# Row maximum over 48 keys for each half of 16 queries, in place of 64 keys for all 32, with keys and queries laid down by halves

## The chip, the cores and the metric

One Trainium2 chip; the kernel runs on one of its cores. The metric is the device time of one execution in microseconds (us), from the first to the last instruction. Of the kernel before, three runs are given.

## The reference

One transformer layer on 16 sequences of 512 tokens, width 128, in float32: attention, then a mixture of experts, each with a layer norm ahead and a residual behind.

```python
# attention: 16 heads of 8, 4 key/value heads, a window of 32 tokens
q, k = rope(rms_norm(x @ Wq.T)) * q_gain, rope(rms_norm(x @ Wk.T))
mask = (pos[:, None] >= pos[None, :]) & (pos[:, None] - pos[None, :] < 32)
att = softmax(where(mask, q @ k.T / sqrt(8), lowest))      # each kv head serves 4 heads
y = pair_mix(att @ v)                                      # 2x2 mix of neighbouring heads
x = x + y @ Wo.T
# experts: top 2 of 8, gates with a jitter threshold
x = x + sum_e gate_e * (silu(n @ w_gate[e].T) * (n @ w_up[e].T)) @ w_down[e].T
```

Since the window is 32 tokens, a query needs 32 keys: its own and the 31 before it.

## The kernel before

The 8192 tokens are 64 blocks of 128 (four blocks a sequence), and a block is four chunks of 32 tokens. A chunk's queries need the keys of their own chunk and of the chunk before it, 64 keys in all, of which each query's mask leaves at most 32.

The attention stage is a software pipeline. A pass `s` runs one step of each stage, each on another block: block `s - 5` is normalised, `s - 6` projected, `s - 7` rotated, `s - 8` transposed, `s - 9` scored, and so on to `s - 13`, which is multiplied with the values, and `s - 27`, which is scattered to the experts. Each engine has its passes written out in order, and semaphores tie the engines together. The order of an engine's instructions within a pass is the order of the code.

Of each block:

- VectorE transposes `tq` in squares of 32x32 into `qk` (L1011): columns 0 to 128 hold the queries (four heads `j` of 32 queries), 128 to 256 the keys of the chunk itself, one group of 32 columns per kv head `g`, zero outside that head's rows.
- SyncE copies these keys, shifted down one chunk, into columns 256 to 384 (L320; L322 takes the first chunk's from the block before, except in the first block of a sequence). TensorE's scores wait for both (`kp_in`).
- TensorE (`attend`) puts masks into the four PSUM banks `chb` by a product with identities (`eyes` and `masks`, L633), adds for block `a = s - 9` the scores with a query on each partition ("near scores", L637), and for block `b = s - 11` the transposed scores, keys on partitions, less the maximum (L641, L646).
- VectorE takes the maximum of block `s - 10` (`largest`, L946; two instructions, each over two banks). TensorE turns it (L691), ScalarE copies it to `stm` (L490), and two passes later it is taken off the transposed scores.
- ScalarE takes the exponential (L429) into `pT`; TensorE multiplies it with the values `vext` (`weigh_values`, L592). The values have columns of ones, which give the softmax sums.

The values go to a DRAM tensor once a sequence (L313) and come back one pass later in another order, in four loads of `vext`, one per kv head, each over 32 partitions (L330). They stand in SyncE's order between the shifted keys of one block and the next:

```python
sp.wait_ge(tr_ok, t + 1)      # keys of block t are transposed
sp.dma_start(...)             # L320, L322: its shifted keys
...
for g in range(KV):           # once a sequence, L330
    sp.dma_start(vext[g * WIN:(g + 1) * WIN, ...], src[:, :, :, g * HD:(g + 1) * HD]).then_inc(v_in, 16)
```

After them, at the end of the pass or the start of the next, come a piece of the expert weights (L300, L302) or a fill (L350) while there are any, and the load of the `x` of a later sequence (L292). `weigh_values` of a sequence's first block, two passes after the loads are issued, waits for all of them (`v_in`) besides the exponential (`exp_ok`); it then makes 56 matmul instructions, of any other block 64. A float32 matmul is two instructions.

From pass 77 on, the expert stage takes over (weights of one expert at a time, blocks of 128 rows), with the last steps of the first stage in between.

Of the kernel before, what the change touches and what calls it, by code (L numbers as in the profile page):

```python
# [8 lines left out]
BF16 = mybir.dt.bfloat16  # L9
# [6 lines left out]
P = 128  # L16
# [3 lines left out]
WIN = 32  # L20
CH = P // WIN
TPS = SEQ // P
NT = SEQS * TPS
TOK = SEQS * SEQ
QF, KF = HEADS * HD, KV * HD
RF = QF + KF
# [33 lines left out]
MEM = 8  # L60
# [82 lines left out]
def kernel_body(nc, x, w_proj, rope, gain, wo_self, wo_pair, mix_self, mix_pair, w_router,  # L143
                w_gu, w_dn, ident_in, eyes_in, masks_in, selg_in, tri_in, region_in, cells_in, out):
# [7 lines left out]
    with ExitStack() as ctx:  # L152
# [16 lines left out]
        eyes, masks = sb("eyes", [P, P], BF16), sb("masks", [P, 3, 4 * P], BF16)  # L169
        selg, selr = sb("selg", [P, P]), sb("selr", [P, P], F32R)  # L170
        tri = sb("tri", [P, 2, P], BF16)
# [96 lines left out]
        for_mask = ((eyes, eyes_in), (masks, masks_in), (selg, selg_in))  # L268
# [21 lines left out]
        def _(sp):  # L290
# [13 lines left out]
            def step(s):  # L304
# [12 lines left out]
                if t is not None:  # L317
                    r = t % 8
                    sp.wait_ge(tr_ok, t + 1)
                    sp.dma_start(qk[WIN:P, r, 2 * P:3 * P], qk[0:P - WIN, r, P:2 * P]).then_inc(kp_in[r], 16)  # L320
                    if t % TPS:
                        sp.dma_start(qk[0:WIN, r, 2 * P:3 * P], qk[P - WIN:P, r - 1, P:2 * P]).then_inc(kp_in[r], 16)  # L322

                q = group(s, L_XT + 2)
                if q is not None:
# [89 lines left out]
        def _(act):  # L415
# [15 lines left out]
            def step(s):  # L431
# [122 lines left out]
        def _(pe):  # L554
# [21 lines left out]
            def weigh_values(t):  # L576
# [3 lines left out]
                pe.wait_ge(v_in, (t // TPS + 1) * KV * 16)  # L580
# [35 lines left out]
            def attend(s):  # L616
# [9 lines left out]
                lo, hi = 0 if a is not None else 2 * P, 4 * P if b is not None else 2 * P  # L626
                for c in range(CH):
                    form = 0
                    if c == 0 and a is not None and a % TPS == 0:
                        form = 1  # L630
                    if c == 0 and b is not None and b % TPS == 0:
                        form = 2
                    last = nc.tensor.matmul(chb[:, c, lo:hi], eyes[rows[c], :], masks[rows[c], form, lo:hi],  # L633
                                            start=True, stop=False, skip_group_check=True)
                if a is not None:
                    for c in range(CH):
                        last = nc.tensor.matmul(chb[:, c, 0:2 * P], qk[rows[c], a % 8, 0:P], qk[rows[c], a % 8, P:3 * P],  # L637
                                                start=False, stop=(b is None), skip_group_check=True)
                if b is not None:
# [4 lines left out]
                    for half in range(2):  # L644
                        for c in range(CH):
                            last = nc.tensor.matmul(chb[:, c, (2 + half) * P:(3 + half) * P],  # L646
                                                    qk[rows[c], b % 8, (1 + half) * P:(2 + half) * P],
                                                    qk[rows[c], b % 8, 0:P],
# [124 lines left out]
        def _(dve):  # L773
# [170 lines left out]
            def largest(t, pair):  # L944
                src = chb[:, 2 * pair:2 * pair + 2, 0:2 * P].rearrange("p c (h g k) -> p c g h k", h=2, g=KV)
# [3 lines left out]
            def step(s):  # L949
# [523 lines left out]
```

## Time and profile before

| | |
|---|---|
| median of 3 runs | 549.37 us (543.51, 549.37, 550.72) |
| the profiled execution | span and own time 543.5 us, mean granted TensorE clock 0.969 |
| busy over the span | TensorE 477.4 us (88%), weight loads 420.7 (77%), VectorE 427.7 (79%), ScalarE 369.7 (68%), GpSimd 346.8 (64%) |
| attention stage | to about 280 us |
| expert stage | the rest |

A busy share is an average over two stages with different limits. TensorE's matmuls overlap, so their busy time is that of their union. In the rows, PE is TensorE, PEld its weight loads, DVE VectorE, ACT ScalarE, POOL GpSimd and SP SyncE; a q behind the name is the engine's queue of instructions that issue DMAs. `out<-in` names what an instruction writes and reads, `xN` how many are merged in a row. "[0.50 <-ACT pT L429]" is idle time of the engine ahead of the row and what the profile names as its end; where a wait is for several semaphores and the one named had long been given, it was another.

### The profile page before, as it was taken

The numbers are of one execution on the slowest core, as the hardware profiler recorded it, in microseconds if no ns is written. First come the engines' busy times: TensorE is split into PE (matmuls) and PEld (weight loads), VectorE is DVE, ScalarE is ACT, GpSimd is POOL, SyncE is SP. The second block draws the span as 40 slices with busy tenths as digits, with TensorE's granted clock in tenths as the row PEclk, the third lists the DMA queues.
The fourth block names the chain that finished last, engine by engine and source line by source line (L and its number), as shares of the span: only waits on it lengthen the run. The fifth ranks groups of instructions, "written<-read, shape, count | busy, mean of one in ns | idle before, by whom it ended". The sixth has DMA issues, their size and how long they took to land. (4 is left out here: it accounts for less than half of the span.)

```text
span 543.5 us, 25617 instructions
## 1 busy us (share of the span) xinstructions
PE 477.4 (88%) x8607; PEld 420.7 (77%) x8607; DVE 427.7 (79%) x1702; ACT 369.7 (68%) x1170; POOL 346.8 (64%) x536
## 2 busy tenths in 40 slices
PE   3788989898899889999886889798999999999990
PEld 1466777777677777777764789796999999999990
DVE  5778899999989999999999465965666666666664
ACT  4456877777677777778654887575677777777760
POOL 3333334787767877778864757875466776674674
PEclk9989999999999999999998599999999999999996
DMA  8223334344323322322232234354565565565553
GB/s 241 60 78 87 81 76 95 75 110 91 90 55 78 79 57 50 66 55 63 61 86 66 73 100 137 87 138 134 152 166 162 140 173 157 154 174 141 155 148 100
DMA packets 126319, 58.31 MB, mean 107 GB/s; under 512 B 54000, under 2 KB 121712, under 8 KB 126192
## 3 DMA queue, kind: packets, MB, share of 16 engines
q1 hardware_dynamic: 117424, 38.99, 28.7%
q0 software_dynamic: 8192, 16.79, 11.2%
q8 instruction: 73, 1.20, 0.9%
q10 hardware_dynamic: 576, 0.88, 0.5%
q14 instruction: 54, 0.44, 0.3%
HBM read 28.11 MB, written 24.58 MB: 97 GB/s over the span
## 5 line engine op out<-in xcount | busy, mean ns | idle before, releaser
L1307 POOL DMA_INDIRECT expert_in<-xn,slot_r x128 | 127.1, 993 | 67.6 <-DVE slot_r L929 42.4
L1369 POOL DMA_INDIRECT ga<-expert_out,row_all x128 | 122.7, 959 | 66.2 <-issue 39.7
L734 PE MATMUL chb<-xbT,wcur 128*128 128x128 f32 x1144 | 153.9, 278 | 0.0
L734 PEld LDWEIGHTS chb<-xbT,wcur 128*128 128x128 f32 x1144 | 141.9, 195 | 0.0
L429 ACT ACTIVATE pT<-chb 128x512 f32<-128x512 f32 x128 | 76.6, 599 | 71.8 <-PE chb L646 46.2
L1260 DVE TENSOR_TENSOR hT<-sil,chb 128x256 f32<-128x256 f32 x143 | 60.1, 420 | 75.2 <-ACT sil L519 73.5
L536 ACT COPY wcur<-wgu 128x512 f32 x143 | 89.9, 629 | 6.1 <-issue 5.8
L519 ACT ACTIVATE sil<-chb 128x256 f32<-128x256 f32 x143 | 54.9, 384 | 56.7 <-PE chb L734 51.1
L946 DVE TENSOR_REDUCE mx<-chb 128x8 f32<-128x512 f32 x128 | 85.6, 677 | 5.1 <-PE chb L646 4.8
L592 PEld LDWEIGHTS pv<-vext,pT 128*32 128x32 f32 x3968 | 44.5, 110 | 21.5 <-issue 12.8
L592 PE MATMUL pv<-vext,pT 128*32 128x36 f32 x3968 | 53.1, 202 | 8.5 <-ACT pT L429 6.0
L1333 POOL TENSOR_TENSOR tq<-t,rr 128x128 f32<-128x128 f32 x64 | 27.0, 422 | 44.5 <-issue 40.1
L759 PE MATMUL pp<-wdn,hT 128*128 x288 | 46.4, 284 | 3.3 <-DVE yb L1267 2.7
L668 PE MATMUL pp<-wp,xyT 128*128 128x192 f32 x128 | 40.1, 397 | 5.5 <-ACT xyT L442 2.4
L759 PE MATMUL pv<-wdn,hT 128*128 x284 | 43.8, 277 | 1.3 <-DVE yb L1267 1.1
L751 PE MATMUL tp<-ident,xb 128*128 128x128 f32 x143 | 40.3, 282 | 4.1 <-DMA xb<-expert_in 2.6
L759 PEld LDWEIGHTS pp<-wdn,hT 128*128 128x128 f32 x288 | 38.2, 193 | 6.2 <-issue 5.5
L637 PE MATMUL chb<-qk 32*128 32x256 f32 x512 | 41.2, 394 | 0.0
L646 PE MATMUL chb<-qk 32*128 32x128 f32 x1024 | 40.8, 275 | 0.0
L524 ACT COPY xbT<-tp 128x128 f32<-128x128 f32 x143 | 37.2, 260 | 3.6 <-PE tp L751 3.5
L759 PEld LDWEIGHTS pv<-wdn,hT 128*128 128x128 f32 x284 | 37.3, 191 | 2.2 <-issue 1.9
L442 ACT COPY xyT<-tp 128x384 f32<-128x384 f32 (+2 forms) x78 | 32.5, 416 | 8.2 <-PE tp L572 4.3
(141 smaller groups left out, 1022.5 us busy)
## 6 DMA issues: line engine op xcount, KB each, us to landing
xb<-expert_in SPq DMA_DIRECT2D x143, 64.0 KB
expert_out<-yb SPq DMA_DIRECT2D x71, 128.0 KB
xa<-x SPq DMA_DIRECT2D x16, 256.0 KB, 3.5
out<-oo SPq DMA_DIRECT2D x31, 128.0 KB
qk<-qk SPq DMA_DIRECT2D x64, 48.0 KB
wgu<-w_gu SPq DMA_DIRECT2D x16, 128.0 KB
expert_in<-xn,slot_r POOLq DMA_INDIRECT x128
ga<-expert_out,row_all POOLq DMA_INDIRECT x128
```

Source lines behind the costliest of these rows:

```text
L429: nc.scalar.activation(pT[:, t % 4, two, :], chb[:, two, 2 * P:4 * P], ACT.Exp).then_inc(exp_ok, 1)
L519: nc.scalar.activation(sil[:, b % 2, :], chb[:, b % 4, 0:FF], ACT.Silu).then_inc(sil_ok, 1)
L536: nc.scalar.copy(wcur[:, b % 3, :], wgu[:, e, :]).then_inc(wcur_ok, 1)
L592: last = nc.tensor.matmul(pv[row:row + WIN, col:col + VX], pT[:, t % 4, c, at:at + WIN], values, start=(half == 0), stop=(half == 1 or first),
L637: last = nc.tensor.matmul(chb[:, c, 0:2 * P], qk[rows[c], a % 8, 0:P], qk[rows[c], a % 8, P:3 * P], start=False, stop=(b is None), skip_gr ...
L646: last = nc.tensor.matmul(chb[:, c, (2 + half) * P:(3 + half) * P], qk[rows[c], b % 8, (1 + half) * P:(2 + half) * P], qk[rows[c], b % 8, ...
L734: last = nc.tensor.matmul(chb[:, b % 4, n * P:(n + 1) * P], wcur[:, b % 3, n * P:(n + 1) * P], xbT[:, b % 4, :], start=True, stop=True)
L759: last = nc.tensor.matmul(dn_ps[b % 2][:, 0:DIM], hT[:, b % 4, k * P:(k + 1) * P], wdn[:, e, k, :], start=(k == 0), stop=(k == 1))
L946: nc.vector.tensor_reduce(mx[:, t % 4, 2 * pair:2 * pair + 2, 0:KV], src, AX.XY, ALU.max, negate=True).then_inc(max_ok, 1)
L1260: nc.vector.tensor_tensor(hT[:, b % 4, :], sil[:, b % 2, :], chb[:, b % 4, FF:2 * FF], ALU.mult).then_inc(hT_ok, 1)
L1307: nc.gpsimd.indirect_dma_start(xs_dram, bass.IndirectOffsetOnAxis(ap=slot_r[:, q % 4, 2 * v + k:2 * v + k + 1], axis=0), xn2[:, t % 16, :] ...
L1369: nc.gpsimd.indirect_dma_start(ga[:, t % 8, j, :], None, ys_dram[0:blocks * P, :], bass.IndirectOffsetOnAxis(ap=row_all[:, t, j:j + 1], ax ...
```

## The change

A chunk's 32 queries are taken as two halves of 16. The first half needs the 16 keys of the previous chunk's first half and all after them up to its own half: 48 keys, and so does the second half, shifted by 16. To make these 48 keys neighbours, queries, keys and values are laid down half by half (half, head, 16) in place of (head, 32), and the shifted keys now stand ahead of the chunk's own keys. In detail:

- `largest` reads 2x192 elements a partition and not 2x256.
- `attend` sets the masks of block `b` with 4 matmuls of 256 columns and those of `a` with 8 of 192 columns, one for each chunk and half, on 32 rows by 64 columns of the array; near scores are 8 matmuls of 192 columns of the same shape. Before, 4 masks of 512 and 4 near scores of 256, on 32 rows by 128 columns. The transposed scores are as many as before and read the queries through a rearranged pattern.
- VectorE's transpose and ScalarE's copy of the maxima write in another order; element counts stay.
- The loads of `vext` become eight, one for each half and kv head, over 16 partitions each. Bytes and pieces of 32 bytes in all stay the same.
- The ones in `vext` come from a new constant `owner`, in one copy after the mask constants have landed, in place of four fills; GpSimd's loop starts after it. The masks have two forms and not three.

```diff
+HALF = WIN // 2
+SEG, NEAR = KV * HALF, 3 * KV * HALF
+A_Q, A_PREV, A_CUR = 0, P, 2 * P
...
-                    for g in range(KV):
-                        sp.dma_start(vext[g * WIN:(g + 1) * WIN, q % 2 * TPS:(q % 2 + 1) * TPS, :,
-                                          g * HD:(g + 1) * HD],
-                                     src[:, :, :, g * HD:(g + 1) * HD]).then_inc(v_in, 16)
+                    for h, g in ((h, g) for h in range(2) for g in range(KV)):
+                        at = h * SEG + g * HALF
+                        sp.dma_start(vext[at:at + HALF, q % 2 * TPS:(q % 2 + 1) * TPS, :, g * HD:(g + 1) * HD],
+                                     src[h * HALF:(h + 1) * HALF, :, :, g * HD:(g + 1) * HD]).then_inc(v_in, 16)
...
-                    nc.scalar.copy(stm[:, t % 4, :], tp[:, TX:TX + P]).then_inc(stm_ok, 1)
+                    nc.scalar.copy(stm[:, t % 4, :].rearrange("p (j h q) -> p h j q", h=2, q=HALF),
+                                   tp[:, TX:TX + P].rearrange("p (h j q) -> p h j q", h=2, q=HALF)).then_inc(stm_ok, 1)
...
-                lo, hi = 0 if a is not None else 2 * P, 4 * P if b is not None else 2 * P
-                for c in range(CH):
...
-                    last = nc.tensor.matmul(chb[:, c, lo:hi], eyes[rows[c], :], masks[rows[c], form, lo:hi],
-                                            start=True, stop=False, skip_group_check=True)
+                halves = [(c, h, slice(h * SEG, (h + 1) * SEG)) for c in range(CH) for h in range(2)]
+                if b is not None:
+                    for c in range(CH):
+                        form = 1 if c == 0 and b % TPS == 0 else 0
+                        last = nc.tensor.matmul(chb[:, c, 2 * P:4 * P], eyes[rows[c], :], masks[rows[c], form, 2 * P:4 * P],
+                                                start=True, stop=False, skip_group_check=True)
                 if a is not None:
-                    for c in range(CH):
-                        last = nc.tensor.matmul(chb[:, c, 0:2 * P], qk[rows[c], a % 8, 0:P], qk[rows[c], a % 8, P:3 * P],
-                                                start=False, stop=(b is None), skip_group_check=True)
+                    for c, h, own in halves:
+                        form = 1 if c == 0 and a % TPS == 0 else 0
+                        nc.tensor.matmul(chb[own, c, 0:NEAR], eyes[rows[c], own], masks[rows[c], form, h * SEG:h * SEG + NEAR],
+                                         start=(b is None), stop=False, tile_position=(c * WIN, h * SEG),
+                                         skip_group_check=True)
+                    for c, h, own in halves:
+                        at = A_PREV + h * SEG
+                        last = nc.tensor.matmul(chb[own, c, 0:NEAR], qk[rows[c], a % 8, A_Q + h * SEG:A_Q + (h + 1) * SEG],
+                                                qk[rows[c], a % 8, at:at + NEAR],
+                                                start=False, stop=(b is None), tile_position=(c * WIN, h * SEG),
+                                                skip_group_check=True)
...
-                src = chb[:, 2 * pair:2 * pair + 2, 0:2 * P].rearrange("p c (h g k) -> p c g h k", h=2, g=KV)
+                src = chb[:, 2 * pair:2 * pair + 2, 0:NEAR].rearrange("p c (n g k) -> p c g n k", n=3, g=KV)
...
-                    nc.vector.transpose(qk[:, t % 8, 0:2 * P], tq[:, t % 4, 0:2 * P]).then_inc(tr_ok, 1)
+                    turned = qk[:, t % 8, :].rearrange("p (a z) -> p a z", a=3)[:, 0:3:2, :]
+                    nc.vector.transpose(turned.rearrange("p a (h i q) -> p a i h q", h=2, q=HALF),
+                                        tq[:, t % 4, 0:2 * P].rearrange("p (a i h q) -> p a i h q", a=2, h=2, q=HALF))\
+                      .then_inc(tr_ok, 1)
...
-            for g in range(KV):
-                nc.gpsimd.memset(vext[g * WIN:(g + 1) * WIN, :, :, KF + g], 1.0).then_inc(c_mem, 1)
-            nc.gpsimd.memset(qk[0:WIN, :, 2 * P:3 * P], 0.0).then_inc(c_mem, 1)
+            pool.wait_ge(c_mask, len(for_mask) * 16)
+            nc.gpsimd.tensor_copy(vext[:, :, :, KF:].rearrange("p t c g -> p (t c) g"),
+                                  owner[:, :].unsqueeze(1).to_broadcast([P, 8 * CH, KV])).then_inc(c_mem, 1)
+            nc.gpsimd.memset(qk[0:WIN, :, A_PREV:A_PREV + P], 0.0).then_inc(c_mem, 1)
```

## Rows read from the trace of the kernel before

**Rows 1.** The page's forty slices of 13.6 us, busy tenths.

```profile
PE   3788989898899889999886889798999999999990
...
DVE  5778899999989999999999465965666666666664
```

**Rows 2.** Busy time and instructions in a stretch; then clock, DMA share, GB/s.

```profile
60.00:255.00 195.00, 177.68 (x4838) 146.57 (x4838) 187.37 (x832) 145.41 (x518) 136.84 (x261) 0.99 0.33 76
```

**Rows 3.** Groups by line and shape, 60 to 255 us: busy, mean ns, idle before.

```profile
L946 DVE TENSOR_REDUCE mx<-chb 128x8 f32<-128x512 f32 x92 | 62.0, 676 | 1.2 <-PE chb L646 1.0 <-issue 0.2
...
L592 PEld LDWEIGHTS pv<-vext,pT 128*32 128x32 f32 x2848 | 32.1, 110 | 16.1 <-issue 10.0 <-ACT pT L429 5.6
...
L1053 DVE TENSOR_REDUCE ss<-sq 128x20 f32<-128x160 f32 x46 | 13.6, 296 | 0.0
```

**Rows 4.** Timeline of TensorE (start, length): masks of blocks 8 and 60.

```profile
47.90 0.40 PE L633 MATMUL chb<-masks,eyes 32*128 32x512 bf16 x4 [0.62 <-ACT stm L490]
...
265.58 0.39 PE L633 MATMUL chb<-masks,eyes 32*128 32x512 bf16 x4
```

**Rows 5.** Timeline of SyncE's queue, 104 to 111 us.

```profile
104.41 0.51 SPq L320 DMA_DIRECT2D qk<-qk  x1
...
105.66 3.43 SPq L330 DMA_DIRECT2D vext<-v_rows  x4
...
110.14 0.52 SPq L320 DMA_DIRECT2D qk<-qk  x1
```

**Rows 6.** Timeline of VectorE, 103 to 122 us: transposes and a maximum.

```profile
103.96 0.42 DVE L1011 STREAM_TRANSPOSE qk<-tq 128x256 f32<-128x256 f32 x1
...
108.42 0.45 DVE L1011 STREAM_TRANSPOSE qk<-tq 128x256 f32<-128x256 f32 x1 [0.17 <-POOL tq L1336]
...
115.43 0.69 DVE L946 TENSOR_REDUCE mx<-chb 128x8 f32<-128x512 f32 x1 [0.18 <-issue]
...
117.31 0.43 DVE L1011 STREAM_TRANSPOSE qk<-tq 128x256 f32<-128x256 f32 x1
...
121.25 0.42 DVE L1011 STREAM_TRANSPOSE qk<-tq 128x256 f32<-128x256 f32 x1
```

**Rows 7.** Timeline of TensorE, 111 to 118 us.

```profile
111.06 0.73 PE L592 MATMUL pv<-vext,pT 128*32 128x36 f32 x56 [0.50 <-ACT pT L429]
...
113.49 0.40 PE L633 MATMUL chb<-masks,eyes 32*128 32x512 bf16 x4 [0.63 <-ACT stm L490]
...
114.81 0.33 PE L566 MATMUL tp<-ident,xh 128*128 128x128 f32 x1
...
117.27 0.39 PE L633 MATMUL chb<-masks,eyes 32*128 32x512 bf16 x4
```

**Rows 8.** Timeline of ScalarE, 107 us: the second exponential of block 20.

```profile
107.07 0.61 ACT L429 ACTIVATE pT<-chb 128x512 f32<-128x512 f32 x1
```

**Rows 9.** Timeline of TensorE, 145 to 153 us.

```profile
145.38 0.73 PE L592 MATMUL pv<-vext,pT 128*32 128x36 f32 x56 [1.33 <-issue]
...
147.81 0.62 PE L633 MATMUL chb<-masks,eyes 32*128 32x512 bf16 x4 [0.62 <-ACT stm L490]
...
152.93 0.39 PE L633 MATMUL chb<-masks,eyes 32*128 32x512 bf16 x4
```

**Rows 10.** SyncE's issues by line: shortest, median and longest in ns.

```profile
L330 SPq DMA_DIRECT2D vext<-v_rows x64: 484/496/2087, 23.5 to 276.5; - x64
...
L274 SPq DMA_DIRECT2D mixs<-mix_self x1: 432/432/432, 4.3 to 4.3; - x1
```

**Rows 11.** Timeline of TensorE in one pass, 203 to 205 us.

```profile
203.56 0.39 PE L633 MATMUL chb<-masks,eyes 32*128 32x512 bf16 x4
...
204.03 0.47 PE L641 MATMUL chb<-stm,selr 32*128 32x256 f32 x4
```

**Rows 12.** Busy time by stretch, columns as in rows 2.

```profile
147.50:151.00 3.50, 3.19 (x35) 2.60 (x35) 2.35 (x12) 0.69 (x2) 3.14 (x6) 0.52 0.38 94
```

**Rows 13.** Timeline of GpSimd: its first sum in the loop.

```profile
10.10 0.35 POOL L1317 TENSOR_TENSOR t<-t 128x80 f32<-128x80 f32 x1 [6.49 <-DVE t L1038]
```

More of the change, by code:

```diff
@@ L59 @@
 C_FIRST = 36
-MEM = 8
+MEM = 5
 S_MOE = NT + L_PV
@@ L143, in kernel_body @@
 def kernel_body(nc, x, w_proj, rope, gain, wo_self, wo_pair, mix_self, mix_pair, w_router,
-                w_gu, w_dn, ident_in, eyes_in, masks_in, selg_in, tri_in, region_in, cells_in, out):
+                w_gu, w_dn, ident_in, eyes_in, masks_in, selg_in, owner_in, tri_in, region_in, cells_in, out):
     xs_dram = nc.dram_tensor("expert_in", (BASE * P, DIM), F32, kind="Internal").ap()
@@ L168, in kernel_body @@
         ident = sb("ident", [P, P])
-        eyes, masks = sb("eyes", [P, P], BF16), sb("masks", [P, 3, 4 * P], BF16)
+        eyes, masks = sb("eyes", [P, P], BF16), sb("masks", [P, 2, 4 * P], BF16)
         selg, selr = sb("selg", [P, P]), sb("selr", [P, P], F32R)
+        owner = sb("owner", [P, KV])
         tri = sb("tri", [P, 2, P], BF16)
@@ L267, in kernel_body @@
         for_rope = ((tab, rope), (gn, gain))
-        for_mask = ((eyes, eyes_in), (masks, masks_in), (selg, selg_in))
+        for_mask = ((eyes, eyes_in), (masks, masks_in), (selg, selg_in), (owner, owner_in))
         for_out = ((wos, wo_self), (wop, wo_pair), (mixs, mix_self), (mixp, mix_pair))
@@ L643, in attend @@
                                          start=False, stop=False, skip_group_check=True)
-                    for half in range(2):
+                    for half, at in enumerate((A_CUR, A_PREV)):
                         for c in range(CH):
                             last = nc.tensor.matmul(chb[:, c, (2 + half) * P:(3 + half) * P],
-                                                    qk[rows[c], b % 8, (1 + half) * P:(2 + half) * P],
-                                                    qk[rows[c], b % 8, 0:P],
+                                                    qk[rows[c], b % 8, at:at + P],
+                                                    qk[rows[c], b % 8, A_Q:A_Q + P]
+                                                    .rearrange("p (h j q) -> p j h q", h=2, q=HALF),
                                                     start=False, stop=(half == 1), skip_group_check=True)
@@ L1432, in _constants @@
     forms = []
-    for prev_s, prev_t in ((old, old.T), (none, old.T), (old, none)):
-        forms.append(np.concatenate([np.tile(m, (1, 4)) for m in (cur, prev_s, cur.T, prev_t)], 1))
-    selg = np.zeros((CH, WIN, KV, WIN))
+    for prev in (old, none):
+        near = [m[:, n * HALF:(n + 1) * HALF] for m in (prev, cur) for n in range(2)]
+        forms.append(np.concatenate([np.tile(m, (1, 4)) for m in (*near, cur.T, prev.T)], 1))
+    eye = np.eye(WIN).reshape(WIN, 2, 1, HALF)
+    selg = np.zeros((CH, WIN, 2, KV, HALF))
+    owner = np.zeros((2, KV, HALF, KV))
     for g in range(KV):
-        selg[:, g, g] = 1
+        selg[:, g, :, g] = 1
+        owner[:, g, :, g] = 1
     cell_e = np.tile(np.arange(EXP), GROUPS[1][1])
@@ L1447, in _constants @@
         "ident_in": np.eye(P, dtype=f),
-        "eyes_in": np.tile(np.eye(WIN), (CH, 4)).astype(bfloat16),
+        "eyes_in": np.tile(np.tile(eye, (1, 1, 4, 1)).reshape(WIN, P), (CH, 1)).astype(bfloat16),
         "masks_in": np.tile(np.stack(forms, 1), (CH, 1, 1)).astype(bfloat16),
         "selg_in": selg.reshape(P, P).astype(f),
+        "owner_in": owner.reshape(P, KV).astype(f),
         "tri_in": np.stack([np.triu(np.ones((P, P)), 1), np.ones((P, P))], 1).astype(bfloat16),
```

11 lines of the change are left out of this document (3 added, 8 removed).

## The prediction

> **What bounds the kernel now.** I read the slices first: up to about 280 us VectorE is at 9 tenths in nearly every slice and TensorE at 8 or 9; after that TensorE alone is full [rows 1]. The change touches only the first stage (attention), so only that stage can gain or lose. Between 60 and 255 us VectorE works 187.37 of 195 us and TensorE 177.68 [rows 2]. Read alone, this says: VectorE is the bound, and the row maximum is its largest group, 62.0 us in 92 instructions of 676 ns [rows 3]. That is what the change makes smaller.
>
> A second look asks how one sequence of four blocks gets its length. The mask matmuls of the first block of a sequence start at 47.90 us and, thirteen sequences later, at 265.58 [rows 4], so a sequence takes 16.74 us. In this, VectorE works 187.37/195 x 16.74 = 16.1 us and TensorE 15.3 [rows 2]. TensorE's 1.5 us of idle time are not spread out: much of it sits in the one pass in which a new sequence of values is first used.
>
> There SyncE's queue comes in. Once a sequence it issues, one after another, the shifted keys of the sequence's last block (104.41), four loads of vext (from 105.66, 3.43 us for the four, with a hiccup in it), a piece of expert weights, a load of x, and only then, at 110.14, the shifted keys of the next block [rows 5]. The transpose that releases the issue at 104.41 ended at 103.96 + 0.42 = 104.38; the one for 110.14 ended at 108.42 + 0.45 = 108.87 [rows 6], so these keys leave 1.27 us late: the queue was busy. TensorE then waits twice. Its first product with the new values starts at 111.06 after 0.50 us of idle time [rows 7], 1.97 us after the last vext issue ended (105.66 + 3.43 = 109.09). The view names ScalarE's exponential as releaser; the exponential that this block needs ended at 107.07 + 0.61 = 107.68 [rows 8], so it is the other semaphore of that wait, the landing of vext. The masks at 113.49 wait 0.63 us more [rows 7], put down to a copy that serves a later block; the keys issued at 110.14 are what is left. The wait for vext comes again, 1.33 us at 145.38 [rows 9]. So there is a loop per sequence. Its first part runs from the transpose's end over SyncE's queue and the landings to the masks, 104.38 to 113.49, 9.1 us. Its second part runs over maxima and transposes of two passes on VectorE to the next such transpose's end, 113.49 to 121.25 + 0.42 = 121.67, 8.2 us [rows 6, 7]. The queue is what is late in the first part, VectorE in the second.
>
> **The change part by part.** *Maximum.* It reads 384 instead of 512 elements per instruction. From 676 ns for 512 elements and 296 ns for the 160 of the sum of squares [rows 3] an element costs 1.08 ns, so 128 fewer are 138 ns; two instructions a block give 0.27 us, 1.1 us a sequence, 17 us over 64 blocks if VectorE alone set the time. Runs of 16 instead of 32 keys are not in the trace; they could cost from nothing to the whole 138 ns. I take nothing, since the present rearranged read is already at the rate of the other.
>
> *Loads of vext.* Four become eight, each over 16 partitions instead of 32. A load of 0.5 KB, one number a partition, takes SyncE 432 ns, a vext load 496 [rows 10]: the cost goes by instruction, hardly by content. So four more are 4 x 0.5 = 2.0 us (1.7 by the smaller row; nothing if the cost halved with the content). Nothing hides them: behind them in the queue stand the weight piece, the x load and the next shifted keys, and TensorE waits both for the last of the eight and for those keys, already late now. The first part of the loop grows by 2.0 us. After the last issue the smaller loads might land sooner than 1.97 us; I take no gain, 1.0 us as the far end.
>
> *Second part of the loop.* With TensorE 2 us later, VectorE has no backlog when the scores come: they take 113.49 to 114.81 = 1.32 us [rows 7]; the first maximum to the transpose's end 115.43 to 117.31 + 0.43 = 2.31 us, less 0.27; then one pass, on TensorE 113.49 to 117.27 = 3.78 us, on VectorE 121.25 - 117.31 = 3.94, less 0.27 = 3.67 [rows 6, 7]. With 0.1 between engines, 1.32 + 0.1 + 2.04 + 3.78 = 7.2 against 8.2: 0.9 us back. Of it I leave 0.1 to TensorE's new order below. Net, a sequence is 2.0 - 0.8 = 1.2 us longer; over the 15 sequences after the first, 18 us.
>
> *TensorE.* Masks are 4 matmuls of 512 columns side by side, near scores 4 of 256 in two instructions each: 1024 columns in a row, 203.56 to 204.03 = 0.47 us [rows 11]. Now there are 4 masks of 256 columns, 8 of 192, and 8 near scores of 192 on half the output columns. If the halves run side by side too, 256 + 192 + 384 = 832 columns, 0.38 us, a gain of 0.09; if they queue, 1408 columns, 0.65 us, a loss of 0.18. The trace has no half-width tiles. I take a loss of 0.1, nearer to queueing, because the switch of tile shape comes on top. When TensorE goes from whole-width work to the 32-column tiles of the values, the weight loads sit idle ("issue") 10.0 us in 46 blocks, 0.22 us a time [rows 3]. The new order goes from 32x128 to 32x64 tiles and back inside the scores, two more switches a block; no row shows these, so 0 to 0.44 us.
> The Trainium skill (TensorEngine Tiling (Array Packing), Key Properties) states that a change of tiling mode drains TensorE, which speaks against this change. By it the upper end would be the one to take, and the sum would be near that of the third rival.
>
> *Clock.* A long idle time in one pass has a second price. After 1.33 us at 145.38 and a wait before the masks at 147.81 [rows 9] the granted clock over 147.5 to 151 was 0.52 [rows 12], mostly the lower of its levels (1.2 and 2.4 GHz), and the pass from these masks to the next, at 152.93, took 5.12 us [rows 9] instead of 3.78. The idle time per sequence, 1.5 us now, becomes some 2.6 us, mostly in one pass. I take such a fall in 4 of 15 sequences at 1.2 us: 5 us; the ends are 0 and 15 times.
>
> *The rest.* GpSimd now waits for the mask constants, one load more than before, ahead of a copy and a fill. It was idle 6.49 us before its first sum at 10.10 [rows 13], which hides much of it; one more load ahead is 0.4 us, and I take that, from 0 to 1. VectorE's transpose writes, and ScalarE's copy of the maxima moves, in pieces of 16: the same element counts, on engines that then have idle time; nothing, up to 0.2 us a pass.
>
> Sum: 18 + 5 + 0.4 = 23 us on the 543.5 us of the profiled execution, which is also the lowest of the three runs. Put on their median, 549.4 + 23 = **572 us**.
>
> **The rivals.** (1) *Faster.* The issue cost follows content, eight small loads take SyncE as long as four large ones, and VectorE's 1.1 us a sequence come through, held back a little by TensorE's 15.3 us: 0.8 us x 16 = 13 us, 536 us. It needs issues of about 0.25 us; the load of one number a partition [rows 10] speaks against it. (2) *No change.* The queue is longer, but the smaller loads land 1.0 us sooner: net 0.2 us x 15, 552 us. For it: 1.97 us lie behind the last issue. Against: the shifted keys, themselves late, are delayed regardless. (3) *Slower still.* Both new switches cost the 0.22 us of rows 3. One pass and one set of scores per sequence lie on the loop, 1.5 x 0.44 = 0.66 us, 10 us over 15 sequences, and the clock falls in most, 8 us more: 572 + 18 = 590 us. It decides from the point where TensorE rather than the queue is late. (4) *The maximum gets no shorter* (short runs): the second part gives back 0.4 instead of 0.8, 6 us more, 578 us.
>
> **How the numbers follow.** Forecast, with or without (4), 0.62, of which 0.04 lies under 2%; (1) 0.12, (2) 0.16, (3) 0.10. Two per cent, 11 us, is about what a measurement of this kernel tells from no change. So faster 0.12, same 0.16 + 0.04 = 0.20, slower 0.58 + 0.10 = 0.68. The range leaves out (1) and about half of (3): it begins at 547, below (2) by some of the runs' spread, and ends at 588.
>
> **What would show it.** Right: eight vext issues of about 0.5 us in a row; the shifted keys after them some 3 us later than their transpose; idle time of about 2 us before the first product of a sequence; masks of first blocks 17.5 to 18.5 us apart; VectorE's busy share in the stage down by some ten points; maxima near 540 ns. Wrong: issues well under 0.43 us, or a sequence of under 16.7 us. If first products wait no longer than now but every pass is longer by the same amount, the cause is the tile shapes, not the queue.

## The result: 7 per cent slower

The changed kernel takes 587.94 us (median of 6 runs, 582.37 to 591.96) against 548.31 for the kernel before (543.51 to 550.72): ratio 1.0712, 95% interval 1.0660 to 1.0764. Its profiled execution took 586.62 us, span 584.8. The loss is 41.3 us of span, and it lies in the attention stage: the first product of the last block (63) starts at 331.65 us in place of 290.46, 41.2 us later, and what follows it takes as long as before. Times are medians of all runs of a kernel, while each ratio here and below leaves out slow runs (over 1.5% above that kernel's fastest) and is taken against runs of the kernel before made beside it, so a ratio need not be that of two medians.

The page's slices of the kernel after (14.6 us each): TensorE, VectorE, granted clock of TensorE.

```profile
PE   3897799888988898899897879979799999999991
DVE  5676578877887886789788865596466676666664
PEclk9997899988897977889799758999999999999997
```

VectorE's nines [rows 1] are gone, but nothing took their place as a full engine: TensorE is no fuller than before and its clock has holes. The same stretch as rows 2, and three pieces around one sequence's start (busy time and instructions of TensorE, its weight loads, VectorE, ScalarE, GpSimd; clock; DMA share; GB/s), kernel after:

```profile
60.00:255.00 195.00, 171.84 (x4715) 128.93 (x4711) 152.84 (x694) 123.19 (x437) 112.13 (x217) 0.89 0.30 67
245.00:247.00 2.00, 1.03 (x56) 1.06 (x56) 0.03 (x1) 0.54 (x3) 1.80 (x4) 0.65 0.28 82
247.00:253.00 6.00, 6.00 (x119) 4.32 (x114) 4.12 (x19) 1.99 (x6) 4.31 (x8) 0.55 0.24 62
253.00:258.00 5.00, 5.00 (x165) 4.05 (x156) 4.57 (x21) 4.37 (x18) 2.29 (x5) 1.00 0.12 30
```

VectorE fell from 187.37 to 152.84 us of 195 [rows 2], 18 points of share. Of these 34.5 us some 28.5 are that fewer blocks fall in the stretch (39 in place of 46); the rest is less than what the shorter maximum takes off, 78 x 124 ns = 9.7 us. The mean clock fell from 0.99 to 0.89. The groups of the stretch by line and shape, for the maximum and TensorE's products with the values:

```profile
L957 DVE TENSOR_REDUCE mx<-chb 128x8 f32<-128x384 f32 x78 | 43.0, 552 | 10.0 <-PE chb L656 9.2
L597 PE MATMUL pv<-vext,pT 128*32 128x36 f32 x2416 | 36.4, 210 | 19.4 <-issue 9.4 <-ACT pT L433 9.3
...
L635 PE MATMUL chb<-masks,eyes 32*128 32x256 bf16 x156 | 11.9, 295 | 3.4 <-DMA qk<-qk 2.7 <-ACT stm L494 0.6
```

The maximum does what it was meant to: 552 ns in place of 676 [rows 3]. VectorE now waits 10.0 us for scores where it waited 1.2, and TensorE stands idle 19.4 us before products with values. The same two TensorE lines of the kernel before stood at 6.5 and 6.4, in this view of it, which rows 3 left out:

```profile
L592 PE MATMUL pv<-vext,pT 128*32 128x36 f32 x2848 | 38.6, 201 | 6.5 <-ACT pT L429 4.1 <-issue 1.8
L633 PE MATMUL chb<-masks,eyes 32*128 32x512 bf16 x184 | 18.6, 388 | 6.4 <-DMA qk<-qk 3.9 <-ACT stm L490 1.7 <-issue 0.4
```

One sequence's start, kernel after. First SyncE's queue, to be read against rows 5; then TensorE, against rows 7 and 9:

```profile
237.29 0.51 SPq L324 DMA_DIRECT2D qk<-qk  x1
...
238.53 4.71 SPq L335 DMA_DIRECT2D vext<-v_rows  x8
243.29 5.12 SPq L324 DMA_DIRECT2D qk<-qk  x2
```

```profile
245.97 1.19 PE L597 MATMUL pv<-vext,pT 128*32 128x36 f32 x56 [2.11 <-issue]
...
249.09 0.40 PE L635 MATMUL chb<-masks,eyes 32*128 32x256 bf16 x4
...
254.44 0.29 PE L635 MATMUL chb<-masks,eyes 32*128 32x256 bf16 x4
```

The eight issues end at 243.24, TensorE's first product comes 2.73 us after that with 2.11 us of idle time ahead of it, and then the clock is at 0.55 while TensorE works 6.00 of 6.00 us. What ends the idle time is the landing of vext: in 14 of the first 15 sequences the product starts 0.09 us after the last landing that the trace has for vext, though the view names an exponential or nothing ("issue"). This sequence's landing is a late one; the mean from the last issue to the product is 1.67 us. From the product to the masks take 3.12 us, from masks to masks 5.35. The next sequence kept its clock and does the same work, with as many instructions, in 1.94 and 4.01 us (TensorE, kernel after; ahead and behind, for the rate, the masks of blocks 8 and 60):

```profile
49.12 0.40 PE L635 MATMUL chb<-masks,eyes 32*128 32x256 bf16 x4 [0.86 <-DMA qk<-qk]
...
265.99 0.93 PE L597 MATMUL pv<-vext,pT 128*32 128x36 f32 x56 [1.40 <-ACT pT L433]
...
267.93 0.29 PE L635 MATMUL chb<-masks,eyes 32*128 32x256 bf16 x4
...
271.94 0.29 PE L635 MATMUL chb<-masks,eyes 32*128 32x256 bf16 x4
...
305.22 0.29 PE L635 MATMUL chb<-masks,eyes 32*128 32x256 bf16 x4
```

Masks of block 8 to masks of block 60 are 256.1 us, 19.7 a sequence against 16.74 [rows 4].

For the experiments each profiled execution is cut the same way, from rows of these timelines: T is the end of the transpose of a sequence's last block on VectorE; the first part goes from T to the masks that open the next sequence, the second from there to the next T. Means over the 15 sequences after the first, in us, and the ratio to the kernel before:

| kernel | ratio (95%) | last vext issue ends | first product | first part | second part | sequence | clock, 60 to 255 |
|---|---|---|---|---|---|---|---|
| before | 1 | T+3.99 | T+6.17 | 8.45 | 8.30 | 16.75 | 0.99 |
| after | 1.0712 (1.0660-1.0764) | T+6.55 | T+8.22 | 10.81 | 8.60 | 19.41 | 0.89 |
| e1, eight loads alone | 1.0627 (1.0557-1.0697) | T+6.36 | T+8.08 | 10.54 | 8.43 | 18.97 | 0.92 |
| e3, short maximum alone | 0.9933 (0.9899-0.9967) | T+4.08 | T+6.40 | 8.63 | 7.93 | 16.56 | 0.99 |
| e5, half tiles alone | 1.0109 (1.0025-1.0193) | T+4.15 | T+6.88 | 9.07 | 8.42 | 17.49 | 1.00 |
| e2, half of the loads earlier | 1.0211 (1.0157-1.0264) | T+4.83 | T+6.86 | 9.32 | 8.14 | 17.46 | 0.99 |
| e6, half of the loads by ScalarE | 1.0083 (1.0044-1.0123) | T+4.27 | T+7.46 | 9.53 | 7.99 | 17.51 | 0.98 |
| e4, six fillers | 1.0703 (1.0602-1.0804) | T+6.83 | T+9.06 | 11.33 | 7.95 | 19.28 | 0.97 |

In the kernel after, the sequences fall into two kinds. Six have the clock at full throughout, 17.77 us each (first product at T+7.92, first part 10.07, second 7.70). Nine have it at the lower level for a part, a mean of 0.82 to 0.91 over the sequence, 20.50 us each (T+8.42, 11.31 and 9.19).

### The profile page after: what moved, and what is told of

Same layout as the page of the kernel before. It is cut to its first block, busy times and chain, and to the rows that moved or that the text cites. A ratio compares the mean times of both kernels' runs of the same rounds, so it can differ in the third digit from the quotient of the medians.

```text
span 584.8 us, 27712 instructions
## 1 busy us (share of the span) xinstructions
PE 511.3 (87%) x9623; PEld 428.7 (73%) x9623; DVE 419.9 (72%) x1702; ACT 370.5 (63%) x1170; POOL 344.7 (59%) x533
## 4 chain that ended last, share of the span: by engine, by line
PE 39%; issue 4%; DVE 3%; SPq 2%; ACT 2%; DMA 1%; POOLq 0%; POOL 0%; ACTq 0%; DVEq 0%
PE chb L745 20%; PE pp L770 5%; PE pv L770 5%; PE tp L762 3%; PE pv L597 1%; PE pm L688 1%; ACT pT L433 1%; PE chb L656 1%; PE pm L605 1%; DMA xb<-expert_in 1%; SPq L387 1%; DMA ga<-expert_out,row_all 0%; PE pp L679 0%; SPq L358 0%; SPq L393 0%
## 5 line engine op out<-in xcount | busy, mean ns | idle before, releaser
L597 PE MATMUL pv<-vext,pT 128*32 128x36 f32 x3968 | 59.1, 211 | 28.9 <-ACT pT L433 18.6
L957 DVE TENSOR_REDUCE mx<-chb 128x8 f32<-128x384 f32 x128 | 70.1, 551 | 17.2 <-PE chb L656 15.9
L597 PEld LDWEIGHTS pv<-vext,pT 128*32 128x32 f32 x3968 | 49.5, 119 | 44.1 <-ACT pT L433 25.2
L679 PE MATMUL pp<-wp,xyT 128*128 128x192 f32 x128 | 44.2, 432 | 4.3 <-DVE t L1052 2.4
L656 PE MATMUL chb<-qk 32*128 32x128 f32 x1024 | 44.5, 297 | 0.0
L1052 DVE TENSOR_TENSOR t<-pp,tab 128x320 f32<-128x320 f32 x64 | 31.1, 486 | 13.8 <-ACT vtok L481 13.0
L656 PEld LDWEIGHTS chb<-qk 32*128 32x128 f32 x1024 | 39.6, 212 | 0.0
```

The source lines that it names most:

```text
L597: last = nc.tensor.matmul(pv[row:row + WIN, col:col + VX], pT[:, t % 4, c, at:at + WIN], values, start=(half == 0), stop=(half == 1 or first),
L957: nc.vector.tensor_reduce(mx[:, t % 4, 2 * pair:2 * pair + 2, 0:KV], src, AX.XY, ALU.max, negate=True).then_inc(max_ok, 1)
```

## The experiments

The theory was that SyncE's queue of eight issues makes the loss. The rivals were the narrower tiles of TensorE, the short runs of the maximum, and the clock, which falls after a wait and might cost more than the wait itself.

**e1, the eight loads alone** (kernel before; the rest as it was).

```diff
-                    for g in range(KV):
-                        sp.dma_start(vext[g * WIN:(g + 1) * WIN, q % 2 * TPS:(q % 2 + 1) * TPS, :,
...
+                    for h, g in ((h, g) for h in range(2) for g in range(KV)):
+                        at = g * WIN + h * half
+                        sp.dma_start(vext[at:at + half, q % 2 * TPS:(q % 2 + 1) * TPS, :, g * HD:(g + 1) * HD],
+                                     src[h * half:(h + 1) * half, :, :, g * HD:(g + 1) * HD]).then_inc(v_in, 16)
```

> The kernel before with one thing changed: the four loads of vext per sequence are eight, each over 16 partitions; layout, masks, scores and maximum stay. Queue theory (four more issues on SyncE's queue make each sequence's values and next shifted keys late, TensorE idles, its clock falls): at least as slow as the whole change, since nothing is given back by a shorter maximum: 1.06 to 1.10 of before, 580 to 600 us, the lower clock level in about half of the sequences. Tile-shape theory (the masks and near scores on 32x64 tiles cost TensorE the time): 1.00 to 1.015, since the queue's delay would be covered.

Measured 583.33 us, 1.0627. The split, with neither the short maximum nor the half tiles, gives 6.3 of the 7.1 points. The groups of 60 to 255 us and an example of the queue, e1:

```profile
L593 PE MATMUL pv<-vext,pT 128*32 128x36 f32 x2522 | 35.8, 205 | 25.0 <-ACT pT L430 13.2 <-issue 10.8
L634 PE MATMUL chb<-masks,eyes 32*128 32x512 bf16 x160 | 17.3, 422 | 5.0 <-DMA qk<-qk 4.1 <-ACT stm L491 0.6 <-DVE qk L1012 0.2
```

```profile
102.07 5.06 SPq L332 DMA_DIRECT2D vext<-v_rows  x8
```

25.0 us of idle time ahead of products with values, more than the 19.4 of the kernel after, and eight issues in 5.06 us. Ten of its 15 sequences lost clock. This settles that the rest of the change isn't needed for most of the loss.

**e3, a shorter maximum alone** (kernel before; the maximum leaves out the last 8 of each 32 keys, so 384 elements without any change of layout).

```diff
-                src = chb[:, 2 * pair:2 * pair + 2, 0:2 * P].rearrange("p c (h g k) -> p c g h k", h=2, g=KV)
+                src = chb[:, 2 * pair:2 * pair + 2, 0:2 * P].rearrange("p c (h g k) -> p c g h k", h=2, g=KV)[:, :, :, :, 0:24]
```

> The kernel before with a maximum over 24 of the 32 keys of each chunk (384 elements an instruction and not 512; 8 keys of each chunk are left out of the maximum, so it is not always the true one). It shows what the shorter maximum is worth alone. If VectorE alone sets the time: 17 us less, 531 us. If the loop of a sequence does, of which VectorE has one part: 0.5 to 0.8 us a sequence, 8 to 12 us less, 536 to 540 us. If TensorE or the queue holds all of it: no change, 545 to 549 us.

Measured 545.92 us, 0.9933: a gain of 0.7%, some 3.7 us. Its row, in the same stretch:

```profile
L946 DVE TENSOR_REDUCE mx<-chb 128x8 f32<-128x384 f32 x94 | 51.1, 545 | 3.4 <-PE chb L646 2.8 <-issue 0.4
```

545 ns in runs of 24 keys, 552 in the kernel after in runs of 16: short runs cost nearly nothing, so the rival of the maximum that gets no shorter is out. But 131 ns off each of 128 maxima are 16.8 us of VectorE's time, and 3.7 came through. The first look's reading, that VectorE at 96% of the stretch was the bound, is refuted.

**e5, the half-width tiles alone** (kernel before; near masks and near scores on 32x64 tiles, over the old 256 columns, not 192).

```diff
-                        last = nc.tensor.matmul(chb[:, c, 0:2 * P], qk[rows[c], a % 8, 0:P], qk[rows[c], a % 8, P:3 * P],
...
+                    for c, h, own in halves:
...
+                        nc.tensor.matmul(chb[own, c, 0:2 * P], eyes[rows[c], own], masks[rows[c], form, 0:2 * P],
...
+                    for c, h, own in halves:
+                        last = nc.tensor.matmul(chb[own, c, 0:2 * P], qk[rows[c], a % 8, own], qk[rows[c], a % 8, P:3 * P],
```

> The kernel before, its layout, loads and maximum kept; only the masks and near scores of block a are made as the change makes them, on 32x64 tiles (8 masks and 8 near scores, one for each chunk and half of the output columns, of 256 columns each, more than the 192 of the change), after 4 masks of 256 columns for block b. Queue theory: a pass of TensorE gets 0.2 to 0.35 us longer, of which the path of a sequence feels about one and a half passes: 1.00 to 1.02, 548 to 558 us. Tile-shape theory, with a drain at each switch on every pass: 1.03 or more, over 565 us.

Measured 557.86 us, 1.0109. TensorE's masks to the next transposes in one pass of e5:

```profile
203.82 0.29 PE L631 MATMUL chb<-masks,eyes 32*128 32x256 bf16 x4
204.04 0.32 PE L636 MATMUL chb<-masks,eyes 32*64 32x256 bf16 x8
204.17 0.61 PE L640 MATMUL chb<-qk 32*64 32x256 f32 x16
...
205.48 0.33 PE L566 MATMUL tp<-ident,xh 128*128 128x128 f32 x1
```

1.66 us where the kernel before took 1.32 [rows 7]; with 192 columns, in the kernel after, it is 1.53 in the median. So the tiles cost 0.2 us a pass, real and small. The three parts alone multiply to 1.0627 x 0.9933 x 1.0109 = 1.067, the whole of 1.0712 within its interval, though e5's tiles are wider than those of the change.

**e2, four of the eight loads earlier** (kernel after; the first four are issued ahead of the same pass's shifted keys, the other four behind them).

```diff
+                if q is not None:
...
+                    load_values(halves[:4])
...
                     sp.wait_ge(tr_ok, t + 1)
...
+                    load_values(halves[4:])
```

> The changed kernel with one thing moved: of the eight loads of vext four are issued ahead of the shifted keys of the same pass, where SyncE otherwise waits about 2 us for the transpose, and four stay behind them. Queue theory: the first part of the loop falls back from 10.8 to about 8.4 us, the idle time and the lower clock with it, and the shorter maximum shows: 0.96 to 1.00 of before, 530 to 548 us. Tile-shape theory: it stays slower, 1.05 to 1.07, 575 to 588 us.

Measured 560.33 us, 1.0211. As many loads of the same size, in other places of the queue: 5.0 of the 7.1 points are gone. The groups of e2 in the stretch:

```profile
L605 PE MATMUL pv<-vext,pT 128*32 128x36 f32 x2767 | 40.3, 203 | 3.0 <-issue 2.2
...
L643 PE MATMUL chb<-masks,eyes 32*128 32x256 bf16 x180 | 13.0, 277 | 12.0 <-DMA qk<-qk 8.2 <-ACT stm L502 2.7 <-DVE qk L1031 1.1
```

The wait ahead of the values fell from 19.4 to 3.0 us; in its place the masks wait 12.0 us, most of it for shifted keys, which now stand behind the loads. What is late in the queue has changed, not that it is late.

**e6, four of the eight loads by ScalarE's queue** (kernel after).

```diff
-                    for h, g in ((h, g) for h in range(2) for g in range(KV)):
+                    for h, g in ((0, g) for g in range(KV)):
...
+                    act.wait_ge(v_saved, (q + 1) * 16)
...
+                    for h, g in ((1, g) for g in range(KV)):
...
+                        nc.scalar.dma_start(vext[at:at + HALF, q % 2 * TPS:(q % 2 + 1) * TPS, :, g * HD:(g + 1) * HD],
+                                            src[h * HALF:(h + 1) * HALF, :, :, g * HD:(g + 1) * HD]).then_inc(v_in, 16)
```

> The changed kernel; four of the eight loads of vext are issued from ScalarE's queue at the end of its pass, four stay on SyncE's behind the keys. Queue theory: SyncE's queue is as long as in the kernel before, so the first part of the loop is back at about 8.5 us, the second near 7.8 at full clock (0.2 us a pass lost to tile shapes): 16.3 us a sequence, 537 to 550 us, 0.98 to 1.00 of before. If the four behind the keys took another 0.5 us or more each by landing between the others, or ScalarE becomes late by its 2 us of issues: 555 to 565 us, like the version with four loads ahead.

Measured 555.89 us, 1.0083. The groups of e6:

```profile
L607 PE MATMUL pv<-vext,pT 128*32 128x36 f32 x2728 | 39.0, 202 | 2.8 <-issue 2.0
L689 PE MATMUL pp<-wp,xyT 128*128 128x192 f32 x89 | 26.5, 379 | 9.7 <-ACT xyT L446 9.1 <-issue 0.2
```

Again the wait ahead of the values is gone (2.8 us), and again another takes a part of its place: ScalarE, which issues now as well, is late with the copy ahead of the projection (9.7 us).

**e7, the same move in the kernel before** (its four loads and what follows them ahead of the shifted keys of the pass).

```diff
-                    sp.dma_start(qk[WIN:P, r, 2 * P:3 * P], qk[0:P - WIN, r, P:2 * P]).then_inc(kp_in[r], 16)
...
                                      src[:, :, :, g * HD:(g + 1) * HD]).then_inc(v_in, 16)
...
+                    sp.dma_start(qk[WIN:P, r, 2 * P:3 * P], qk[0:P - WIN, r, P:2 * P]).then_inc(kp_in[r], 16)
```

> The kernel before, with all four loads of vext issued ahead of the shifted keys of the same pass. If SyncE's queue holds the first part of the loop already in the kernel before (idle time 0.87 us a sequence before the first product and the masks): the values land early, the keys of the next block are no longer late, and a sequence is 0.3 to 0.8 us shorter: 537 to 545 us. If the keys of the same pass are now late instead, by as much as the loads reach past the transpose: 548 to 556 us.

Measured 551.45 us, 1.0017 (0.9973 to 1.0061). The groups of e7:

```profile
L592 PE MATMUL pv<-vext,pT 128*32 128x36 f32 x2848 | 40.7, 203 | 0.9 <-issue 0.3
L633 PE MATMUL chb<-masks,eyes 32*128 32x512 bf16 x184 | 18.4, 383 | 11.8 <-DMA qk<-qk 7.8 <-ACT stm L490 3.8
```

The wait ahead of the values falls from 6.5 to 0.9, the one ahead of the masks rises from 6.4 to 11.8: an even trade. In the kernel before TensorE waited about as long for values as ahead of the masks, and this reordering gained nothing.

**e4 and e8, fillers** (kernel after; six, or three, products that nobody reads, ahead of the wait for the values, to keep TensorE at work).

```diff
+                if t % TPS == 0 and t:
+                    for n in range(FILL):
+                        nc.tensor.matmul(pv[:, 2 * P:3 * P], ident[:, :], ident[:, :], start=True, stop=True,
+                                         skip_group_check=True)
+                pe.wait_ge(v_in, (t // TPS + 1) * 2 * KV * 16)
```

> The changed kernel with six float32 matmuls of 128 columns on a spare part of a PSUM bank, nobody reading them, ahead of the wait for the values in each sequence's first block (about 1.8 us of work where TensorE otherwise idles 0.7 to 2.8 us). Queue and clock theory: the loads are as late as before, but the clock stays up; of the 39 us some 20 go: 560 to 572 us, mean clock from 0.92 to over 0.95. If the fall of the clock is only a companion: no gain, 585 to 592 us.

> The changed kernel with three unread matmuls ahead of the wait for the values and not six (about 0.9 us of work, so that they end before the values land; with six the second part of the loop fell from 8.60 to 7.95 us, but the first product came 0.84 us later). If the fall of the clock costs what the second part shows: the first part as in the changed kernel, 10.8 us, the second 8.0: 18.8 us a sequence, 575 to 581 us. If the time is only moved about: 586 to 590 us.

Measured 588.38 us, 1.0703, and 586.43, 1.0675 (1.0592 to 1.0758). The stretch and two groups of e4:

```profile
60.00:255.00 195.00, 175.57 (x4946) 135.33 (x4945) 154.65 (x708) 123.91 (x444) 114.24 (x221) 0.97 0.30 68
```

```profile
L602 PE MATMUL pv<-vext,pT 128*32 128x36 f32 x2480 | 33.9, 203 | 10.9 <-DMA vext<-v_rows 10.5
...
L640 PE MATMUL chb<-masks,eyes 32*128 32x256 bf16 x156 | 11.5, 282 | 7.3 <-DMA qk<-qk 5.7 <-ACT stm L495 1.3 <-issue 0.2
```

The clock rose from 0.89 to 0.97, and 13 of 15 sequences ran at full clock. The second part fell from 8.60 to 7.95 us as it should. The time didn't move by more than the intervals: both runs came out in the range expected for no gain. In e4 the first product came at T+9.06 in place of T+8.22, and the masks waited 7.3 us in place of 3.4, mostly for keys. The trace divides these 0.84 us. The filler work itself is hardly in them: in 13 of 15 sequences the product starts 0.04 us after the last landing of vext. The last issue ends later (T+6.83 in place of T+6.55), and the landing takes longer, 2.08 us from the last issue in place of 1.53. In 8 of the 15 sequences a 16 KB packet of the queue that the page lists as `q8 instruction` was under way between the last issue and the landing, which then took 2.60 us in the mean; in the other seven it took 1.48. The kernel after has one such sequence, the example above (2.63 us, and 1.45 in the other 14). That the one delays the other is argued from the times alone; no run moved these packets on purpose.

**e9, staged fillers** (kernel after; a semaphore for each load, and one filler after each of five landings, none behind the last).

```diff
+                    for n in range(2 * KV):
+                        pe.wait_ge(v_in[n], (t // TPS + 1) * 16)
+                        if t and 2 <= n < 2 * KV - 1:
+                            nc.tensor.matmul(pv[:, 2 * P:3 * P], ident[:, :], ident[:, :], start=True, stop=True,
+                                             skip_group_check=True)
```

> The changed kernel with one semaphore for each of the eight loads of vext; in a sequence's first block TensorE waits for them one by one and makes an unread matmul of 128 columns (0.3 us) after the third to the seventh, so that it works while it waits and ends before the eighth lands. If the fall of the clock costs what the sequences of the changed kernel differ by (20.5 us at the lower level in a third of the time, 17.8 at full clock): 17.8 us in nearly all sequences, 560 to 570 us. If the clock only goes with the idle time and costs nothing of its own: 583 to 590 us.

Measured 582.39 us, 1.0558 (1.0483 to 1.0632): the clock is at 0.96 and 1.5 points come back, the one gain in the runs with fillers, and far from the 560 to 570 us expected if the clock's fall cost the whole difference between the two kinds of sequences. No run has the eight semaphores without the fillers. The groups of e9:

```profile
L602 PE MATMUL pv<-vext,pT 128*32 128x36 f32 x2480 | 35.6, 205 | 4.9 <-DMA vext<-v_rows 4.3
...
L590 PE MATMUL pv<-ident 128*128 128x128 f32 x100 | 16.0, 290 | 8.4 <-DMA vext<-v_rows 8.3
```

With one semaphore for each load the releaser is no longer guessed: 8.3 + 4.3 us are put down to vext itself, where the view of the kernel after named "issue" and an exponential. Here too the landing is late, 2.07 us after the last issue: 2.77 in the six sequences with a 16 KB packet of `q8 instruction` in between, 1.60 in the other nine.

**e11, masks in one piece again** (kernel after; the near masks joined to the others in one product of 512 columns for each group).

```diff
+                lo, hi = 0 if a is not None else 2 * P, 4 * P if b is not None else 2 * P
...
+                    last = nc.tensor.matmul(chb[:, c, lo:hi], eyes[rows[c], :], masks[rows[c], form, lo:hi],
+                                            start=True, stop=False, skip_group_check=True)
```

> The changed kernel with only the masks as one matmul of 512 columns a chunk, in place of 4 of 256 and 8 of 192. The scores' time on TensorE falls from 1.53 to about 1.42 us a pass. Queue theory: the path of a sequence feels it once or twice: 3 us less at most, 583 to 588 us. Tile-shape theory: the masks of block a are the first on the narrow tiles, and half of the extra time goes: 570 to 578 us.

Measured 587.29 us, 1.0662 (1.0599 to 1.0726): no difference from the kernel after that the intervals can tell. From the masks to the transposes a pass takes 1.60 us in the median, longer than the 1.53 of the kernel after where 1.42 was expected. The masks' eight half-width products aren't what costs.

**e10, what the runs pointed to** (e2, the wide masks, and weight pieces and x loads moved to passes without value loads).

```diff
-                q = group(s, 1)
+                q = group(s, 2)
...
...
+                if s < W_STEP or s % TPS == TPS - 1:
+                    continue
```

> The version with four loads ahead of the keys (560 us), with two more things moved: the masks of both blocks are again one matmul of 512 columns a chunk (a third form of masks, each query's row laid down for its own half; near scores still 8 of 192 columns on 32x64 tiles), and the weight pieces and loads of x are issued in other passes than the loads of vext. Queue theory with 0.2 us a pass for the tile shapes: masks give back 0.1 us a pass, the shorter queue 0.3 us a sequence: 16.7 to 17.0 us a sequence, 545 to 552 us. If the loads ahead of the keys are what holds it: 555 to 560 us.

Measured 555.88 us, 1.0084 (1.0028 to 1.0141). Stretch and groups of e10:

```profile
60.00:255.00 195.00, 184.25 (x5186) 134.72 (x5171) 177.23 (x823) 141.96 (x509) 134.41 (x257) 1.00 0.34 77
```

```profile
L608 PE MATMUL pv<-vext,pT 128*32 128x36 f32 x2847 | 41.4, 202 | 6.4 <-ACT pT L444 4.1 <-issue 1.0
L650 PE MATMUL chb<-masks,eyes 32*128 32x512 bf16 x180 | 17.8, 384 | 3.1 <-DMA qk<-qk 1.9 <-ACT stm L505 1.0 <-issue 0.2
```

Full clock, waits of values and masks no longer than in the kernel before, a sequence of 17.06 us: with the queue relieved the change is still 0.8% slower. TensorE works 184.25 of the 195 us, which is 16.1 us of each sequence where the kernel before had 15.3. Its passes take 1.60 us from the masks to the transposes against 1.32, so the half-width scores may be what takes the maximum's gain; no run tests that alone. No kernel here that takes the true maximum beats the kernel before.

## Why the prediction was right in direction and short in size

Forecast were 572 us with a range of 547 to 588; measured were 587.94, at the very end of it. The span grew by 41.3 us where the sum had 23. The direction and the place are shown; that the time still lies in the range is in part luck, as the range reached so far for the sake of the third rival, of whose two prices one, the tile switches, turned out small.

- *Where the time goes.* Right. The loss is in SyncE's queue: e1 makes most of it alone, and e2, e6 and e10, which place the same eight loads elsewhere (e10 with more moved besides), take most of it away. Of the signs named, the issues, the late keys and the maximum came near what was said; the masks of first blocks, 19.7 us apart, did not (17.5 to 18.5).
- *Loads: 2.0 us a sequence.* Slightly low. The last issue ends 2.56 us later, and the first part grew by 2.36 in the mean (8.45 to 10.81), by 1.74 where the clock stayed up (10.07 against 8.33 for the 13 sequences of the kernel before at full clock). A single issue is not dearer, 449 ns in the median against 496 [rows 10], but eight take 5.04 us (T+1.51 to T+6.55) and not 8 x 0.45 = 3.6: of the hiccups seen in rows 5, issues of 0.94 us and more, there are 18 in 128 issues where the kernel before has 9 in 64.
- *The maximum: 138 ns less.* 124 ns (676 to 552). What it is worth was told too high: 0.8 us a sequence back in the second part. At full clock the second part went from 8.25 to 7.70, 0.55 us back; but e1, whose maximum is as long as before, has the same 7.71 in its five sequences at full clock. So an emptied backlog of VectorE can give all of this without the shorter instruction. Alone, in e3, the shorter instruction brings the second part to 7.88 at full clock; that TensorE's longer scores take this share in the kernel after is likely but not shown.
- *TensorE: 0.1 us a pass.* 0.2 (1.32 to 1.53 from the masks to the transposes), inside the bounds of -0.09 to 0.18 + 0.44 and far from the upper one. By e11, not from the eight mask products.
- *Clock: four falls at 1.2 us, 5 us.* This is the step that failed. Nine sequences ran with the lower clock for a part, and they are 20.50 - 17.77 = 2.7 us longer than the other six, 24.6 us in all. Without them a sequence would be 17.77, and 17.9 (16.74 + 1.2) was forecast for it. Price and count were both too small. The prediction took the price from one pass, 5.12 us against 3.78, and that pass costs here what it said (5.35 against 4.01). It left out the work between the first product and the masks, for which the lower clock held too (3.12 us against 1.94). Together these rows show 1.2 + 1.3 = 2.5 us, with as many instructions and TensorE busy all the time, and this in nine sequences and not four.
- But the 24.6 us are not the clock's alone. In the nine sequences the last vext issue also ended later, T+6.73 against T+6.28, so 0.5 of the 2.7 us lie ahead of the first product. And e4, with 13 of 15 sequences at full clock, got none of it back: those 13 take 18.99 us and not 17.77, their first product coming at T+9.05 and not T+7.92. The clock's loss and the queue's lie largely over each other, where the sum added them as two terms; e9's 1.5 points, some 8 us by the ratio and 4.9 between the two profiled executions, are the most that these runs show to be regained by keeping TensorE at work. The late landings in e4 and e9 may hide a part; a run that holds the clock without them is missing.
- *The rivals.* Faster, by a cost that follows content, is out (449 ns for half the content). No change is out, though the smaller loads do land sooner: 1.67 us from the last issue to the product against 2.18 is 0.5 us gained, not 1.0, while the keys were issued 2.64 us behind their transposes, against the 3 us forecast. The "slower still" case gave 590 us, near the time measured, by two dear tile switches (10 us) and a clock that falls in most sequences (8 us). Its time came and so did the second of its causes, the first didn't: e5 puts the tiles at 1.1%, and the queue's longer delay with the lower clock made the rest.

The sum against the measured: 15 x (17.77 - 16.75) = 15 us (18 forecast), 15 x 2.66 - 15 = 25 us (5 forecast), and 41.3 - 39.9 = 1.4 us outside these sequences (0.4 forecast): 41 in place of 23.

## What to carry to other kernels

A gain on the busiest engine is worth what the loop that sets the period lets through (here 3.7 of 16.8 us), so before halving a transfer in order to serve such an engine, count the issues in the queue that feeds it: the cost went by the number of DMAs, not by their size. Where two things in one queue are both just in time, moving one forward makes the other late. And if a change makes TensorE wait, cost all the work behind the wait at the lower clock (here 2.5 us, in nine of 15 periods), but don't count on getting it back by filling the wait: of 24.6 us some 8 came back at most.

## What the hardware showed unasked

- A full engine by the slices (VectorE at 96% of the stretch) can be bound by waiting elsewhere: taking 131 ns of each 676 ns instruction off it gave 0.7%.
- A DMA issue of half the content costs SyncE about the same (449 ns against 496), and single issues reach 1942 ns. In the trace each of the 18 vext issues of 0.94 us or more ends 0.33 to 0.45 us after a 16 KB packet of the queue listed as `q8 instruction`, and of the 110 shorter ones one does; in the kernel before it is 9 of 9 and none of 55. So the long issues look like SyncE waiting for its own instructions to be loaded, which no run here tested by an edit. The row of the kernel after (shortest, median and longest in ns):

```profile
L335 SPq DMA_DIRECT2D vext<-v_rows x128: 303/449/1942, 23.0 to 319.0; - x128
```

- TensorE busy 171.84 of 195 us still had a mean granted clock of 0.89 (a mix of 1.2 and 2.4 GHz), with the low stretches behind the waits at a sequence's start; in e5, where a sequence's first product with new values waits 0.34 us in the mean in place of 1.70, it was 1.00.
- Half-width tiles (32x64) beside full ones: masks and scores of 256 columns in two halves, as e5 has them, took 0.34 us more a pass than in one piece (1.66 against 1.32), those of 192 columns 0.2 us more. A quarter fewer columns did not make up for it.
